# A graph network's VectorE order: the last chunk's mean ahead of the update of chunk 5, and weight scales in two parts

### What is the reference?

```
# layer 1
h = relu(layernorm(x))
x = x + segment_sum(h[src], dst) @ W.T + b
# layer 2: 12 steps
h = tanh(relu(layernorm(x)) @ W_in + b_in)
repeat 12 times:
    agg  = segment_sum(h[src], dst) / max(deg, 1)
    diff = tanh(gelu(agg @ W1 + b1) @ W2 + b2)
    h    = h + (diff - relu(clearance) * h) * 0.5
x = x + h
```

### What does the change do?

Two edits on VectorE's list; no instruction is added, removed or resized, and no other engine's list changes. In steps 0 to 10, `mean(t, 6)` goes ahead of `update(t, 5)`. In layer 1, the function `weights_scaled` is cut in two: the scales stay after chunk 1, and the four instructions that make the halves of W1 and W2 go after chunk 3.

```diff
-                def weights_scaled():
+                def weights_scales():
                     dve.wait_ge(s_wmall, 16)
...
                     small(nc.vector.tensor_tensor(out_unscale[:, :], mlp_unscale[:, 1:2], mlp_unscale[:, 2:3], ALU.mult))
+
+                def weights_scaled():
                     for w, half, c in ((w1_f32, [v[:, :] for v in w1_half], 0), (w2_f32, [v[:, :, :] for v in w2_half], 2)):
...
                     if c == 1:
+                        weights_scales()
+                    if c == 3:
                         weights_scaled()
...
                     before_tanh(t, NCH - 2)
+                    mean(t, NCH - 1)
                     update(t, NCH - 2)
-                    mean(t, NCH - 1)
                     split_hidden(t, NCH - 1)
```

### What does the profiler show before the change?

One profiled execution on the slowest core, in us unless ns is written; L12 is line 12 of the kernel. 1 busy time (PEld: TensorE's weight loads), 2 busy tenths in 40 slices (PEclk: granted clock), 3 DMA queues, 4 the chain that ended last, 5 costly groups with the idle time before them and its releaser, 6 DMA issues.

```text
span 1378.6 us, 21694 instructions
## 1 busy us (share of the span) xinstructions
PE 1254.9 (91%) x9350; PEld 735.8 (53%) x9350; DVE 910.0 (66%) x1327; ACT 327.5 (24%) x701; POOL 9.4 (1%) x20
## 2 busy tenths in 40 slices
PE   3766557789999999999999999999999999999997
PEld 2633545545655555555555555555555555555555
DVE  8999999965446566564756656566554756656555
ACT  0500348835531111111112111111111112111112
POOL 2000000000000000000000000000000000000000
PEclk9678989999999999999999999999999999999998
DMA  3000000021100000000000000000000000000100
GB/s 116 2 1 8 2 1 1 2 70 46 35 1 1 1 1 1 0 1 1 1 1 1 1 1 1 0 1 1 1 1 1 1 1 1 1 1 1 48 22 26
DMA packets 11989, 13.98 MB, mean 10 GB/s; under 512 B 2006, under 2 KB 10486, under 8 KB 11510
## 3 DMA queue, kind: packets, MB, share of 16 engines
q1 hardware_dynamic: 10520, 11.99, 2.7%
q10 hardware_dynamic: 1374, 0.61, 0.2%
HBM read 7.70 MB, written 4.89 MB: 9 GB/s over the span
## 4 chain that ended last, share of the span: by engine, by line
PE 64%; DVE 10%; ACT 2%; issue 2%; DVEq 0%
PE psum L871 49%; PE psum L919 7%; PE psum L929 7%; DVE work L1219 1%; DVE work L1260 1%; DVE work L1239 1%; DVE work L1232 1%; DVE state L1262 1%; DVE agg L1212 1%; ACT work L1062 1%; DVE parts L1264 1%; DVE work L1217 1%; DVE work L1229 1%; PE psum L883 0%; ACT work L1017 0%
## 5 line engine op out<-in xcount | busy, mean ns | idle before, releaser
L871 PE MATMUL psum<-adj,parts 128*128 128x512 f16 (+3 forms) x4508 | 876.5, 351 | 3.8 <-PEq L674 2.1
L871 PEld LDWEIGHTS psum<-adj,parts 128*128 128x128 f16 x4508 | 437.0, 98 | 388.8 <-issue 4.5
L1062 ACT ACTIVATE work<-work 128x512 f32<-128x512 f32 (+2 forms) x85 | 49.2, 579 | 581.9 <-DVE work L1239 581.9
L1212 DVE TENSOR_TENSOR agg<-psum,rdeg 128x512 f32<-128x512 f32 (+3 forms) x85 | 52.4, 616 | 193.1 <-PE psum L871 191.5
L1057 ACT ACTIVATE work<-psum,b_col,gelu_scale 128x512 f32<-128x512 f32 (+2 forms) x170 | 113.9, 720 | 239.6 <-PE psum L919 239.6
L1232 DVE SCALAR_TENSOR_TENSOR work<-work,mlp_scale 128x512 f16<-128x512 f32 (+2 forms) x170 | 117.0, 688 | 6.0
L929 PEld LDWEIGHTS psum<-w_half,work 128*128 128x128 f16 x1800 | 107.3, 98 | 22.0 <-issue 7.1
L919 PE MATMUL psum<-work,w_half 128*128 128x512 f16 (+2 forms) x510 | 111.5, 355 | 7.8 <-DVE work L1219 7.0
L929 PE MATMUL psum<-w_half,work 128*128 128x128 f16 x1800 | 114.9, 220 | 2.9 <-DVE work L1232 2.2
L1229 DVE TENSOR_SCALAR work<-work,mlp_scale 128x512 f16<-128x512 f32 (+2 forms) x170 | 76.4, 449 | 61.1 <-PE psum L929 38.9
L1239 DVE SCALAR_TENSOR_TENSOR work<-psum,out_unscale,rows 128x512 f32<-128x512 f32 (+2 forms) x85 | 58.1, 684 | 45.9 <-PE psum L929 45.9
(11 more groups left out here) (164 smaller groups left out, 725.0 us busy)
## 6 DMA issues: line engine op xcount, KB each, us to landing
x_scratch<-parts SPq DMA_DIRECT2D x1, 1600.0 KB, 5.2
parts<-x_scratch SPq DMA_DIRECT2D x1, 1600.0 KB, 6.6
rdeg<-rdeg_scratch SPq DMA_DIRECT2D x1, 1568.0 KB, 7.5
work<-x_scratch SPq DMA_DIRECT2D x4, 256.0 KB, 2.8
x_scratch<-work SPq DMA_DIRECT2D x4, 256.0 KB, 2.0
work<-x_scratch SPq DMA_DIRECT2D x3, 192.0 KB, 2.4
x_scratch<-work SPq DMA_DIRECT2D x3, 192.0 KB, 1.8
state<-in_L_gnn_W SPq DMA_DIRECT2D x2, 128.0 KB, 2.1
```

The lines of the kernel that those rows point to most:

```text
L871: last = nc.tensor.matmul(bank_of(n)[:, 0:width(c)], parts[:, at:at + D], adj[:, k * NP + cols(c).start:k * NP + cols(c).stop], start=(k = ...
```

### How long did it take before?

| | |
|---|---|
| median of 3 runs | 1379.04 us (1378.48 to 1380.32) |
| the profiled execution: its time / its span | 1380.3 us / 1378.6 us |
| PE busy | 1254.9 us, 91% of the span |
| DVE busy | 910.0 us, 66% |
| ACT busy | 327.5 us, 24% |
| building `adj` | 0 to 293 us of the span |
| layer 1 | 293 to 395 us |
| one step of layer 2 | 82.70 us |

### Did it help?

The kernel now needs 0.76% less time.

The changed kernel is faster: 1368.78 us (1367.94 to 1370.87, 4 runs) against 1379.68 us (1378.48 to 1380.48, 4 runs), a ratio of 0.9924 with a 95% interval of 0.9907 to 0.9941. Timed again later on one chip, it was 1369.66 us (5 runs) against 1378.64 us (15 runs): 0.9928 (0.9915 to 0.9942), 9.0 us less. That this is the forecast to the tenth is partly luck: the interval reaches from 8.0 to 11.7 us.

What follows compares the result with a forecast made beforehand. TensorE was taken to bound the kernel, busy for 91% of the span. Gains of 7.5 us (steps) and 1.5 us (layer 1) summed to 9.0, so 1379.04 us would become 1370.1, range 1368.9 to 1372.3.

Steps and rivals of the forecast that it cites:

- The stall's size: Wait of `project_up(6)` for chunk 6's mean: 0.68 us start to start, not 0.51; 7.5 us gained in 11 steps.
- The idle column's 5.6 us: Worth of the eleven step stalls if each is only the 0.51 us that the profile lists as TensorE's wait.
- the rival of half a gain: Steps and layer 1: only the idle column comes back, 6.9 us in all, so 1372.1 us; chance 7%.
- The wait that was added: VectorE, ahead of chunk 6's mean: it waits some 1.1 us for TensorE's sum, and chunk 5's update queues behind.
- The spare 1.26 us ahead of `project_up(6)` and 0.63 ahead of the split: Step: mean ready 1.26 us before TensorE needs it; VectorE has 0.63 us spare before splitting chunk 6's hidden values.
- The further 0.56 us up to `project_down(6)`: Step: from the split's inputs being ready at 548.29 to `project_down(6)` starting at 548.85, counted as cover for a late update.
- Layer 1: Moving the halves lets chunk 2's copy start earlier; `product(3)` comes 1.49 us earlier; gain 1.5 us, bounded below by 0.
- everything behind it 1.49 us earlier: Layer 1: all that follows `product(3)` moves forward by the same 1.49 us as `product(3)` itself.
- the signs: Expected profile after; in layer 1 no wait ahead of `product(2)`, and `product(3)` with a wait like the 0.35 of `product(5)`.
- The cover for the halves: Layer 1, VectorE ahead of chunk 4's copy: 1.81 us of halves fit into 2.37 us idle, with 0.56 to spare.
- A step is TensorE's list played without a break, but for about 0.66 us: Step before the change: TensorE busy for 82.04 of 82.70 us, the break put down to `project_up(6)`'s single wait.
- TensorE idle for nothing: Sign expected in the profile after: steps of 82.02 us in which TensorE has no idle time.

Runs made afterwards that it cites:

- the delays: Changed kernel with the product in chunk 6's mean repeated in steps 0 to 10: once more (0.65 us later) 1369.55 us; three times more (1.95 us later) 1379.69 us.

### Why was the prediction right?

- **The stall's size.** Eleven stalls at 0.68 us by start times were to give 7.5 us; the stretch of the steps became 7.51 us shorter in the first profile and, between the second profiles, 7.56. The idle column's 5.6 us, and with it the rival of half a gain, is refuted. The rule of the Trainium skill that was weighed there (TensorE: Matmul & The Clock Gate, "Step-by-step: what each phase is for"), that the drain of one matmul overlaps the fill of the next, agrees with these traces.
- **The wait that was added.** The mean was to start 1.1 us after VectorE came free; it waits 1.08. The spare 1.26 us ahead of `project_up(6)` and 0.63 ahead of the split were measured as 1.26 and 0.62, and the delays agree: 0.65 us fit in, 1.95 did not. The further 0.56 us up to `project_down(6)` was too high; about 0.42 of it was cover.
- **Layer 1.** `product(3)` was to come 1.49 us earlier counted from the first products; it came 1.43 earlier. The chain to it begins at chunk 2's copy: from the copy's start to `product(3)` it is 11.38 us in both kernels. The copy was due 6.03 us after its group's first matmul, as chunk 4's was before (351.10 - 345.07), but starts after 6.08 (323.90 - 317.82), and `product(2)` 0.03 us later than the sums alone allow. The same 0.05 us now stands at chunk 4's copy behind the moved halves (346.92 - 340.84), for all the 0.74 us of idle time ahead of it, and from `product(3)` to `product(5)` it is 23.02 us (358.30 - 335.28) in place of 22.95. With the halves after chunk 2, chunk 4's copy is back at 6.03. So "everything behind it 1.49 us earlier" was a little high: 1.43 us at `product(3)`, 1.36 behind `product(5)`. Why a copy close behind these small instructions (scales or halves) comes 0.05 us later is open. Of the signs, `product(3)` was to wait 0.35 us and waits 0.20, as before the change (0.19). The cover for the halves, forecast as 0.56 us, is 0.74: an instruction on VectorE begins before the end of the record ahead of it (L1184 would end at 344.49 in the trace after, the first half starts at 344.41), and the copy comes later by what is said above.
- **The sum.** 9.0 us were forecast, and the stretches that hold the change give 1.36 + 7.51 = 8.9. The medians gave 10.9 in the first comparison and 9.0 in the second. The first profile's span was 12.3 us shorter, 3.4 more than the two terms (1.43 + 7.51) account for: 1.32 ahead of layer 1, 1.49 up to `product(0)`, 0.62 behind the first `project_up` of step 11, less the 0.07 behind `product(3)`. All but the 0.07 lie where the change touches nothing. The first median, 1368.78, lies 0.1 us below the 1368.9 at which the stated range began. That end took 0.56 us for scatter, from three runs; the runs of the kernel before have since spread over 3.2 us, so this term was too small. (1379.04 - 9.0 is 1370.04; the 1370.1 of the forecast comes of the terms before rounding, 7.48 + 1.49.)
- **What it missed.** "A step is TensorE's list played without a break, but for about 0.66 us" was wrong in its second half. It took the sum of busy time for a measure of breaks, and put all of the 0.66 us down to one wait of 0.51. The other 0.15 was the sign of three more waits of 0.2 us each, most of which hid behind the record ends. They stood in both kernels and did not move the forecast. "TensorE idle for nothing" did not come either: the 0.14 us are left in the step.

### What carries over to other kernels?

Measure a stall on TensorE from start to start: the columns ahead of it at their steady spacing against the time that they took. The records hide about 0.17 us of each stall here, and what is left of a stall of 0.2 us gets no bracket. Before an instruction is moved ahead on an in-order engine, work out when its last input comes and how long the one behind it can then wait; if both are covered, the whole stall comes back (0.68 of 0.68 us here); if not, part of it is lost again, and with 1.95 us of delay all of it was. Covers read from rows were off by up to 0.15 us here, so test one with a delay.

### What did the runs show of the hardware?

Ahead of layer 1 TensorE stood idle for the same 2.13 us in each of the ten traces, and then ran its first matmuls at one of two clock levels or the other. The first matmuls of layer 1 in the timeline, and the stage of the first 3.2 to 3.5 us, of the kernel before:

```profile
292.81 13.21 PE L871 MATMUL psum<-adj,parts 128*128 128x512 f16 x55 [2.13 <-PEq L674]
```

```profile
292.80:296.00 3.20, 3.19 (x8) 1.14 (x9) 3.15 (x2) 0.00 (x0) 0.00 (x0) 0.52 0.30 84
```

and of the changed kernel:

```profile
291.49 11.71 PE L871 MATMUL psum<-adj,parts 128*128 128x512 f16 x55 [2.13 <-PEq L674]
```

```profile
291.50:295.00 3.50, 3.50 (x17) 1.61 (x18) 3.46 (x2) 0.00 (x0) 0.00 (x0) 1.00 0.27 77
```

The number ahead of the DMA share is the granted clock. 0.52 is the level of 1.2 GHz for nearly all of the stretch, 1.00 that of 2.4 GHz: 8 matmuls in 3.20 us against 17 in 3.50. In the kernel before, the mean granted clock of the 2.13 idle us is 0.92, so it fell before the first matmul. The changed kernel drew the high level in one profile and not in the other (11.60 and 12.94 us to `product(0)`), so the change alone does not decide it. Of all ten profiles six were high (11.59 or 11.60 us, among them each edit alone) and four low (12.94 to 13.26, among them both of the kernel before); whether the kernel before ever draws the high level is not shown. What decides was not tried. It is worth about 1.5 us here, as much as the whole second edit. The last product of the program, 12 matmuls behind 2.2 us of idle time, differs likewise: 1.44 us at 0.50 in both profiles of the kernel before, 0.83 at 1.00 and 1.12 at 0.67 in those of the changed one.
